# Values' weights without sign by ScalarE, and row maxima of two neighbouring banks in one operation

**Trace summary.** How to read it: one execution, slowest core, us unless ns; L and a number is a source line. 1 busy time by engine, 2 the same in 40 slices (tenths; PEclk the granted TensorE clock), 3 DMA queues, 4 the chain that set the end, 5 groups by cost and what they waited for, 6 DMA issues and landing times.

```text
span 1050.3 us, 26710 instructions
## 1 busy us (share of the span) xinstructions
PE 1001.6 (95%) x10372; PEld 788.4 (75%) x10372; DVE 911.0 (87%) x1544; ACT 790.9 (75%) x992; POOL 744.0 (71%) x623
## 2 busy tenths in 40 slices
PE   4798999999999999999999999999999989999997
PEld 2465787877778877787877778787887857878776
DVE  7795999999999999999999999997857668888887
ACT  4575777877777787877778777877788678878885
POOL 3686898989889898989989899898878680000000
PEclk9996999999999999999999999999999999999999
DMA  8498162634537153453715445272830533134100
GB/s 216 167 278 178 30 151 43 137 85 84 125 59 152 41 129 94 75 129 66 141 48 121 107 62 141 55 137 50 216 124 29 212 90 73 26 66 67 24 11 11
DMA packets 141072, 106.37 MB, mean 101 GB/s; under 512 B 112361, under 2 KB 116978, under 8 KB 140178
## 3 DMA queue, kind: packets, MB, share of 16 engines
q1 hardware_dynamic: 140946, 104.67, 42.8%
HBM read 36.28 MB, written 17.89 MB: 52 GB/s over the span
## 4 chain that ended last, share of the span: by engine, by line
PE 39%; POOL 31%; issue 19%; DVE 7%; ACT 3%; DMA 1%; POOLq 0%; SPq 0%; DVEq 0%; ACTq 0%
POOL prob_lo L481 26%; PE psB L1174 5%; PE psA L1198 4%; PE psA L1201 4%; POOL qk L1010 4%; PE psA L1410 3%; PE psB L1426 3%; PE psB L1428 3%; PE psA L1412 3%; PE psA L1411 3%; PE psB L1427 3%; PE psB L1228 2%; DVE mxp L607 2%; PE psB L1230 2%; PE psB L1232 2%
## 5 line engine op out<-in xcount | busy, mean ns | idle before, releaser
L481 POOL TENSOR_TENSOR prob_lo<-prob,prob_hi 128x512 f16<-128x512 f32 x468 | 551.7, 1202 | 63.7 <-ACT prob L875 59.5
L874 ACT ACTIVATE prob_hi<-psA 128x1024 f16<-128x1024 f32 (+1 forms) x288 | 281.7, 978 | 153.9 <-PE psA L1201 83.8
L607 DVE TENSOR_REDUCE mxp<-psB 128x1 f32<-128x512 f32 (+3 forms) x640 | 347.8, 600 | 23.2 <-PE psB L1179 11.3
L875 ACT ACTIVATE prob<-psA 128x1024 f32<-128x1024 f32 (+1 forms) x288 | 280.9, 975 | 0.0
L1198 PE MATMUL psA<-Qx,Kx 69*128 69x512 f32 (+3 forms) x640 | 240.8, 381 | 2.7 <-ACT prob L875 1.9
L1228 PEld LDWEIGHTS psB<-v,prob_hi 128*128 128x128 f16 x2176 | 200.2, 96 | 57.5 <-issue 27.7
L1228 PE MATMUL psB<-v,prob_hi 128*128 128x65 f16 x2176 | 234.2, 193 | 8.2 <-POOL prob_lo L481 6.5
L1230 PE MATMUL psB<-v,prob_hi 128*128 128x64 f16 x2176 | 233.1, 195 | 0.0
L1232 PE MATMUL psB<-v,prob_lo 128*128 128x65 f16 x2176 | 231.5, 191 | 0.0
L1201 PE MATMUL psA<-Ql,Kl 128*128 128x512 f32 (+3 forms) x640 | 230.0, 369 | 0.0
L1174 PE MATMUL psB<-Kx,Qx 68*128 68x512 f32 (+3 forms) x640 | 207.1, 413 | 2.1 <-DVE mxp L607 0.6
(11 more groups left out here) (188 smaller groups left out, 1442.1 us busy)
## 6 DMA issues: line engine op xcount, KB each, us to landing
Kl<-qk_parts SPq DMA_DIRECT2D x128, 128.0 KB, 2.9
Ql<-qk_parts SPq DMA_DIRECT2D x64, 192.0 KB, 3.3
Kx<-qk_parts SPq DMA_DIRECT2D x64, 128.0 KB
v<-v_scratch SPq DMA_DIRECT2D x32, 256.0 KB, 5.7
att_scratch<-att SPq DMA_DIRECT2D x14, 512.0 KB, 4.2
Qx<-qk_parts SPq DMA_DIRECT2D x32, 192.0 KB
v_scratch<-prob_hi SPq DMA_DIRECT2D x16, 256.0 KB, 2.5
v_scratch<-prob_lo SPq DMA_DIRECT2D x16, 256.0 KB, 2.7
```

The lines of the kernel that those rows point to most:

```text
L481: engine.tensor_tensor(strip(prob_lo, h, j), prob[:, j % (2 * NP), c0:c1], strip(prob_hi, h, j), ALU.subtract).then_inc(s_pl[low_by(h, j)], 1)
L607: red = dve.tensor_reduce(mxp[:, qt, k0 // TB:k0 // TB + 1], ring(k)[:, col:col + w], AX.X, ALU.max)
L874: act.activation(prob_hi[:, 2 * n:2 * n + 2, :].rearrange("p a b -> p (a b)")[:, c0:c1], scores, ACT.Exp)
L875: act.activation(prob[:, 2 * (p % NP):2 * (p % NP) + 2, :].rearrange("p a b -> p (a b)")[:, c0:c1], scores, ACT.Exp).then_inc(s_exp, 1)
```

**Timings so far.**

| | before |
|---|---|
| median of 3 runs | 1053.55 us (1051.83 to 1054.58) |
| the profiled execution | 1052.14 us, span 1050.3 us |
| TensorE matmuls busy | 1001.6 us, 95% |
| TensorE weight loads busy | 788.4 us, 75% |
| VectorE busy | 911.0 us, 87% |
| ScalarE busy | 790.9 us, 75% |
| GpSimd busy | 744.0 us, 71% |
| the chain that ended last | PE 39%, POOL 31%, issue 19%, DVE 7%, ACT 3% |

**Computes.**

```python
h = _layernorm(x, axis=-1) * (1 + ca) + sa
qkv = jnp.einsum('bsd,dhf->bshf', h, w_qkv) + b_qkv        # 16 heads, f = 3 * 64
q, k, v = jnp.split(qkv, 3, axis=-1)
q = q * cos + _rotate_half(q) * sin
k = k * cos + _rotate_half(k) * sin
scores = jnp.einsum('bhqd,bhkd->bhqk', q, k) / jnp.sqrt(jnp.float32(f))
scores = scores + alibi[None]
scores = jnp.where(causal == 0, -1000000000.0, scores)
weights = jax.nn.softmax(scores, axis=-1)
attn = jnp.einsum('bhqk,bhkd->bqhd', weights, v)
x = x + ga * (jnp.einsum('bshd,hdm->bsm', attn, w_out) + b_out)
h = _layernorm(x, axis=-1) * (1 + cb) + sb
x = x + gb * experts(h)                                    # 8 experts, relu, hidden 512, gated
```

**Modification.** The values' weights without sign are made by ScalarE (with the function Abs), between the second and the third block of the input, and the rounding of these weights moves there with it, from behind the first block. TensorE runs the first projection ahead of the bound, and VectorE the rotation terms of that block ahead of the bound's reduction. GpSimd fills the table of maxima earlier, and rounds the alibi rows after the remainders of the input. Where two neighbouring maxima banks hold one full segment each, both are in one step, don't wrap round the ring, and go to places of the table that are one apart in the row or the block, one reduction over both replaces two: of the 34 banks of a head these are 3 and 4, 9 and 10, 16 and 17, 19 and 20, 21 and 22, 24 and 25, 27 and 28, 30 and 31.

```diff
--- before.py
+++ after.py
@@ -87,6 +87,24 @@
     RING_AT.append(list(range(len(RING), len(RING) + len(_new))))
     RING += _new
 assert len(RING) % NR == 0 and NPAIR % NP == 0
+
+
+
+
+def reductions():
+    m = 0
+    while m < NM:
+        n, step = 1, 0
+        if m + 1 < NM and (m + 1) % NR and any({m, m + 1} <= set(entries) for entries in RING_AT) and \
+                len(MAXES[m]) == len(MAXES[m + 1]) == 1:
+            (qt, k0, _, _, _), (next_qt, next_k0, _, _, _) = MAXES[m][0], MAXES[m + 1][0]
+            step = (next_qt - qt) * NB + (next_k0 - k0) // TB
+            n = 2 if step in (1, NB) else 1
+        yield m, n, step
+        m += n
+
+
+REDUCTIONS = list(reductions())
 
 
 def ring_before(k, projecting, projected):
@@ -368,6 +386,7 @@
         s_bd = sem("value_bound")
         s_bvo = sem("value_bias_projected")
         s_wvh = sem("value_weights_high")
+        s_wva = sem("value_weights_without_sign")
         s_wvl = sem("value_weights_low")
         s_ld_wo = sem("output_weights_loaded")
         s_ga = sem("gates_quantised")
@@ -570,8 +589,7 @@
             link(dve.tensor_scalar(spread_row, ones[:], bound, None, ALU.mult))
             first_scale(2)
             first_scale(3)
-            dve.wait_ge(s_ld_wv, 16)
-            link(dve.scalar_tensor_tensor(wv_abs, wv_f, -1.0, wv_f, ALU.mult, ALU.max), "bound")
+            mark["bound"] = n[0]
 
             def rope(g, b, bank):
                 t = slice(b * TB, (b + 1) * TB)
@@ -597,15 +615,25 @@
                 dve.tensor_tensor(qk_parts[g.par][:, 1, t], qk[:, t], qk_parts[g.par][:, 0, t],
                                   ALU.subtract).then_inc(s_lo, 1)
 
-            def reduce_bank(g, k):
-                m = RING[k][1]
-                wait(dve, s_mm, g.count(NM, m + 1))
-                if m == 0:
-
-                    wait(dve, s_m, g.count(1, 0))
-                for qt, k0, w, col, _ in MAXES[m]:
-                    red = dve.tensor_reduce(mxp[:, qt, k0 // TB:k0 // TB + 1], ring(k)[:, col:col + w], AX.X, ALU.max)
-                red.then_inc(s_red, 1)
+            def reduce_banks(g, entries):
+
+                at = {RING[k][1]: k for k in entries if RING[k][0] == "max"}
+                for m, n, step in REDUCTIONS:
+                    if m not in at:
+                        continue
+                    bank = 1 + at[m] % NR
+                    wait(dve, s_mm, g.count(NM, m + n))
+                    if m == 0:
+                        wait(dve, s_m, g.count(1, 0))
+                    if n > 1:
+                        qt, k0, _, _, _ = MAXES[m][0]
+                        kb = k0 // TB
+                        to = mxp[:, qt:qt + n, kb] if step == NB else mxp[:, qt, kb:kb + n]
+                        red = dve.tensor_reduce(to, psB[:, bank:bank + n, :], AX.X, ALU.max)
+                    else:
+                        for qt, k0, w, col, _ in MAXES[m]:
+                            red = dve.tensor_reduce(mxp[:, qt, k0 // TB:k0 // TB + 1], psB[:, bank, col:col + w], AX.X, ALU.max)
+                    red.then_inc(s_red, n)
 
             def maxima(g):
                 wait(dve, s_red, g.count(NM, NM))
@@ -679,11 +707,11 @@
                         for b in range(NB - 1):
                             if BLOCK_END[b] // 2 + (not PARTED[BLOCK_END[b] // 2]) == p:
                                 normalise(h, b)
-                    for k in RING_AT[p] if index(h) or p >= AHEAD else ():
+                    if maximum and (index(h) or p >= AHEAD):
+                        reduce_banks(h.plus(1), RING_AT[p])
+                    for k in RING_AT[p]:
                         kind, n = RING[k]
-                        if kind == "max" and maximum:
-                            reduce_bank(h.plus(1), k)
-                        elif kind == "turn" and maximum:
+                        if kind == "turn" and maximum:
                             negate(h.plus(1), k)
                         elif kind == "proj" and projecting:
                             rope(h.plus(3), n, ring(k))
@@ -706,12 +734,12 @@
             first = Head(0, 0)
             dve.wait_ge(s_mod, 2)
             link(dve.tensor_tensor(hTl[:, 0:TB], qk[:, 0:TB], hTh[:, 0:TB], ALU.subtract), "hTl")
+            dve.wait_ge(s_ld_tab, 16 * (len(bias_loads) + len(table_loads)))
+            rope(first, 0, psB[:, 2, :])
             dve.wait_ge(s_bd, 1)
             link(dve.tensor_reduce(vscale[:, 0:1], psV[:].rearrange("p a b -> p (a b)"), AX.X, ALU.max))
             link(dve.tensor_scalar(vscale[:, 1:2], vscale[:, 0:1], 1e-30, 2.0 ** -15, ALU.max, ALU.mult))
             link(dve.reciprocal(vscale[:, 2:3], vscale[:, 1:2]), "scale")
-            dve.wait_ge(s_ld_tab, 16 * (len(bias_loads) + len(table_loads)))
-            rope(first, 0, psB[:, 2, :])
 
             dve.wait_ge(s_set, POOL_MAXIMA)
             for step in range(STEPS):
@@ -726,14 +754,12 @@
                                              ALU.subtract).then_inc(s_vcopy_v, 1)
                 for g, b in at_step(FIRST_ROPE_AT, step):
                     rope(first, b, psB[:, (b + 2) % NB, :])
-                for e in firsts(step):
-                    reduce_bank(first, e)
+                reduce_banks(first, firsts(step))
             maxima(first)
 
             negate(first, RING.index(("turn", 0)))
             for p in range(AHEAD):
-                for k in RING_AT[p]:
-                    reduce_bank(first.plus(1), k)
+                reduce_banks(first.plus(1), RING_AT[p])
             for j in (0, 1):
                 if low_by(first, j) == 0:
                     weights_low(dve, first, j)
@@ -916,7 +942,9 @@
                                scale=modc[:, 1:2]).then_inc(s_mod, 1)
                 if b == 0:
                     weights_high(first)
+                elif b == 1:
                     act.wait_ge(s_ld_wv, 16)
+                    act.activation(wv_abs, wv_f, ACT.Abs).then_inc(s_wva, 1)
                     act.copy(wv_hi, wv_f).then_inc(s_wvh, 1)
             weights_high(first.plus(1))
             act.wait_ge(s_bd, 1)
@@ -1048,16 +1076,16 @@
             pool.tensor_copy(eye16[:], eye[:])
             pool.tensor_copy(maskq[:], masks[:, 0, :])
             pool.tensor_copy(maskk[:], masks[:, 1, :]).then_inc(s_set, 1)
+            pool.memset(mxp[:], -3.0e38).then_inc(s_set, 1)
             projection_weights_low(first)
             pool.wait_ge(s_wvh, 1)
             pool.tensor_tensor(wv_lo, wv_f, wv_hi, ALU.subtract).then_inc(s_wvl, 1)
-            pool.wait_ge(s_ld_ext, 16)
-            pool.tensor_copy(Ql[:, 1, :], stage[:, T:2 * T]).then_inc(s_alibi, 1)
-            pool.memset(mxp[:], -3.0e38).then_inc(s_set, 1)
             for b in range(1, NB):
                 c = slice(b * TB, (b + 1) * TB)
                 pool.wait_ge(s_mod, 2 * (b + 1))
                 pool.tensor_tensor(hTl[:, c], qk[:, c], hTh[:, c], ALU.subtract).then_inc(s_xl, 1)
+            pool.wait_ge(s_ld_ext, 16)
+            pool.tensor_copy(Ql[:, 1, :], stage[:, T:2 * T]).then_inc(s_alibi, 1)
             for b in range(NB):
                 sum_block(first, b)
                 if b:
@@ -1275,15 +1303,16 @@
 
             def bound_values():
                 pe.wait_ge(s_v0, mark["bound"])
+                pe.wait_ge(s_wva, 1)
                 for c in range(2):
                     mm = pe.matmul(psV[:, c, :], spread_row, wv_abs[:, c * TB:(c + 1) * TB],
                                    start=True, stop=True)
                 mm.then_inc(s_bd, 1)
 
             first = Head(0, 0)
-            bound_values()
             pe.wait_ge(s_v0, mark["hTl"])
             project(first, 0, psB[:, 2, :])
+            bound_values()
             pe.wait_ge(s_wvh, 1)
             pe.wait_ge(s_wvl, 1)
             pe.wait_ge(s_v0, mark["scale"])
```

**Forecast.** VectorE was taken as fullest (518.0 of 550 us), though little of the chain ending last is its. About 2 us from reductions and around 1 us at the start, together about 3.5 of 1053.55, gave 1050.0 us, range 1044 to 1055.

**After the run.** About level: a run takes 0.36% more time than it did.

The kernel became slightly slower: 1058.08 us median (1056.68 to 1059.45, 7 runs) against 1054.58 (1051.80 to 1055.56, 7 runs) of the kernel before, a ratio of 1.0036 with a 95% interval of 1.0022 to 1.0051. The profiled execution took 1059.45 us with a span of 1057.7 us. The two profiled executions lie 7.3 us apart and the medians 3.5, since the one of before was near its fastest and the one of after is its slowest. What follows is therefore measured inside the spans, where the difference repeats from head to head.

A forecast was written before the change was run, and what follows sets the result against it.

The forecast's parts named there:

- how much of VectorE's saved time comes through: Heads' row-maximum reductions: 10 to 15% of VectorE's 17 us saved should reach the end, about 2 us.
- what the pairing costs: Heads' paired banks: TensorE might wait for a pair to free its first bank; 7 us named, not in the sum.
- The size: Heads' reductions: 128 of 640 operations go, each with an estimated fixed part of 0.135 us, 17 us of VectorE time.
- The share: Heads' reductions: some 10 to 15% of the 17 us should come through, about 2 us.
- a way to slower: Heads' pairs: TensorE waits about 0.54 us for 13 of 128, 7 us; about 1057 us; slower by over 0.3% 0.14.
- 1 us gained at the start: Start of the run, where the chain runs through the maxima reductions: around 1 us gained.
- The opening: Opening 30 us: about 2.0 + 1.2 - 1.7 us on the chain, counted as 0.5 to 1.5 us gained.
- its first step: Opening, VectorE's rescale of 3.14 us: moving GpSimd's subtraction away may take about 2 us from VectorE's chain.

**Why the prediction was wrong.**

The forecast was a gain of about 3.5 us (1050.0 us, range 1044 to 1055, chance of over 0.3% faster 0.46); measured was a loss, 1058.08 against 1054.58 us. The main cause is the pairing of the banks late in each head (24 and 25, 27 and 28, 30 and 31 of 34), which stand in a ring of three buffers between TensorE and VectorE. With only those three pairs in, and the five early ones out, the kernel took 1057.73 us and each head, from its last maxima operation to the next head's, 45.94 us; with only the five early ones in it took 1054.24 us and each head 45.62, as before (45.63; the kernel before took 1054.78 us beside these). The new opening alone took 1053.14 us, which is no measurable difference.

**Two steps failed: how much of VectorE's saved time comes through, and what the pairing costs, which the sum put at nothing.** In place of about 3 us gained in the reductions, nothing came through, and each of the twelve heads in the middle lost 0.30 us, 3.7 us together.

First the gain. The forecast took 128 removed operations to save 0.135 us each, 17 us in all, and let 10 to 15% of it reach the end. Both factors were too high.

- The size. An operation on one bank lasts 0.68 us, but neighbours start 0.60 us apart: the tail of one overlaps the next. Three in a row lasted 1.87 us, a pair and a single took 1.80 (398.31 to 400.11). So a pair saves 0.07 us, 9 us in all, and not the difference of the durations. The Trainium skill, "Vector Engine (DVE) Microarchitecture Reference", section 5.2, gives a fixed cost of about 75 ns per instruction after the overlap in the queue, measured on instructions back to back; the traces here agree with 0.07 us a merged pair.
- The share. Nothing came through. A stretch of one head on VectorE in the kernel before,

```profile
391.38 1.28 DVE L607 TENSOR_REDUCE mxp<-psB 128x1 f32<-128x512 f32 x2
392.57 0.82 DVE L481 TENSOR_TENSOR prob_lo<-prob,prob_hi 128x512 f16<-128x512 f32 x1
393.32 1.87 DVE L607 TENSOR_REDUCE mxp<-psB 128x1 f32<-128x512 f32 x3
395.12 1.59 DVE L597 TENSOR_TENSOR qk_parts<-qk,qk_parts 128x512 fp32r<-128x512 f32 x1
396.63 1.87 DVE L607 TENSOR_REDUCE mxp<-psB 128x1 f32<-128x512 f32 x3
```

and after:

```profile
396.36 1.21 DVE L632 TENSOR_REDUCE mxp<-psB 128x2 f32<-128x1024 f32 x1
397.50 0.89 DVE L500 TENSOR_TENSOR prob_lo<-prob,prob_hi 128x512 f16<-128x512 f32 x1
398.31 1.22 DVE L632 TENSOR_REDUCE mxp<-psB 128x2 f32<-128x1024 f32 x1
399.44 0.67 DVE L635 TENSOR_REDUCE mxp<-psB 128x1 f32<-128x512 f32 x1
400.04 1.66 DVE L615 TENSOR_TENSOR qk_parts<-qk,qk_parts 128x512 fp32r<-128x512 f32 x1
401.62 1.21 DVE L632 TENSOR_REDUCE mxp<-psB 128x2 f32<-128x1024 f32 x1
```

The subtraction behind each pair lasts 0.07 us longer (0.89 for 0.82, 1.66 for 1.59), and from 391.38 to the last group it is 5.25 us before and 5.26 after. Against the start of this stretch the second subtraction starts 0.06 us earlier than before (3.68 for 3.74) and ends 0.01 later, so the saving is swallowed there. GpSimd works through nearly all of it in both kernels; what holds the subtractions is not shown. That five pairs alone left the head at 45.62 us says the same of the whole head.

**The cost was named in the forecast, as a way to slower with about 1057 us at its end, but left out of the sum; slower by over 0.3% had a chance of 0.14.** It said that a pair starts when its second bank is scored and frees the first 0.54 us later, with a loss when TensorE waits for it. Late in the head VectorE is behind and TensorE does wait. TensorE's weight loads for the maxima banks 27 and 28, 29 to 31, in the kernel before:

```profile
397.44 0.19 PEld L1174 LDWEIGHTS psB<-Kx,Qx 68*128 68x128 f32 x1
397.96 0.19 PEld L1174 LDWEIGHTS psB<-Kx,Qx 68*128 68x128 f32 x1 [0.33 <-DVE mxp L607]
399.60 0.30 PEld L1174 LDWEIGHTS psB<-Kx,Qx 68*128 68x128 f32 x2
400.30 0.19 PEld L1174 LDWEIGHTS psB<-Kx,Qx 68*128 68x128 f32 x1 [0.41 <-DVE mxp L607]
```

and after:

```profile
402.89 0.30 PEld L1202 LDWEIGHTS psB<-Kx,Qx 68*128 68x128 f32 x2 [0.32 <-DVE mxp L632]
404.75 0.19 PEld L1202 LDWEIGHTS psB<-Kx,Qx 68*128 68x128 f32 x1
405.17 0.30 PEld L1202 LDWEIGHTS psB<-Kx,Qx 68*128 68x128 f32 x2 [0.23 <-DVE mxp L632]
```

Before, bank 27 was scored while VectorE still reduced 25, and TensorE waited only for 28. After, 27 and 28 both stand behind the pair 24/25: set against the `mx<-mxp` with which the maxima before them ended (360.13 and 365.05), bank 27 comes at 37.84 us instead of 37.31, bank 29 at 39.70 instead of 39.47. TensorE did not wait longer in the trace's account (0.32 against 0.33 us, and from 150 to 700 us its loads for the maxima waited 11.3 us for reductions against 15.8 before); what it lost is the overlap, one bank's scoring of 0.23 us that used to lie inside VectorE's time. A count of waits can't show that, only the order can. With banks 25 and 26 merged in place of 24/25 and 27/28, and 30/31 as in the change, so that bank 28 must wait for 26 as well, TensorE stood for 0.83 us at bank 28, each head took 46.12 us and the kernel 1061.90.

The other part, as far as the order shows it, is the late start, on VectorE. Before, it went through 27 to 31 without a pause,

```profile
398.97 3.07 DVE L607 TENSOR_REDUCE mxp<-psB 128x1 f32<-128x512 f32 x5
401.96 0.74 DVE L583 SCALAR_TENSOR_TENSOR qk<-psB,bqk_sb,cs 128x512 f32<-128x512 f32 x1
```

and after it pauses before 29 (0.17 us) and before the last pair (0.10), which needs bank 31 with its mask:

```profile
403.90 1.22 DVE L632 TENSOR_REDUCE mxp<-psB 128x2 f32<-128x1024 f32 x1
405.29 0.69 DVE L635 TENSOR_REDUCE mxp<-psB 128x1 f32<-128x512 f32 x1 [0.17 <-PE psB L1202]
406.08 1.23 DVE L632 TENSOR_REDUCE mxp<-psB 128x2 f32<-128x1024 f32 x1
407.22 0.74 DVE L601 SCALAR_TENSOR_TENSOR qk<-psB,bqk_sb,cs 128x512 f32<-128x512 f32 x1
```

From bank 27 to the rotation term it is 2.99 us before and 3.32 after. Taking the last pair apart brought the head from 45.93 to 45.79 us, which leaves 0.16 of the 0.30 us with the two pairs before it. The runs part the loss by pair; that these two shares are the late release and the late start is read from the order and not shown. As for the size: the forecast let one pair in ten wait 0.54 us, 7 us in all, and took 3.5 us of gain off it; the trace has about 0.30 us in each of the twelve heads and 4.6 us over the fifteen from the first `mx<-mxp` to the last (679.55 to 684.19), and no gain. That its 1057 us came near the measured 1058.08 is in part luck.

**A longer operation beside GpSimd is not the cause.** The low part of a projected block that VectorE makes just behind the last maxima lasts 0.68 us in each of the twelve heads before, and 1.6 to 1.8 us in eight of them after. But four heads of the kernel after have it at 0.68 us, and they took 45.88 to 45.91 us, hardly less than the 45.94 to 45.96 of most others:

```profile
181.49 0.68 DVE L615 TENSOR_TENSOR qk_parts<-qk,qk_parts 128x512 fp32r<-128x512 f32 x1
...
227.41 1.79 DVE L615 TENSOR_TENSOR qk_parts<-qk,qk_parts 128x512 fp32r<-128x512 f32 x1
```

So it carries some 0.05 of the 0.30 us at most. With the last pair apart it is short in every head, so of the 0.14 us put down to that pair, 0.10 to 0.14 are its own.

**The first head loses most.** From the last value tile's remainder to the first head's `mx<-mxp` it was 8.84 us before (78.74 to 87.58) and 11.01 after (79.23 to 90.24). TensorE's granted clock was 1.00 from 48 to 80 us in both, with its matmuls busy for 28.95 and 28.16 of these 32 us; from 80 to 84 us it was 0.62 and 0.67, and from 84 to 100 us 0.50, the 1.2 GHz level. So most banks of this stretch take about twice as long to score (matmuls of 512 columns follow each other at 0.43 us instead of 0.23) and VectorE's operations don't. After:

```profile
83.59 1.23 DVE L632 TENSOR_REDUCE mxp<-psB 128x2 f32<-128x1024 f32 x1 [1.35 <-PE psB L1202]
84.73 0.68 DVE L635 TENSOR_REDUCE mxp<-psB 128x1 f32<-128x512 f32 x1
86.33 1.22 DVE L632 TENSOR_REDUCE mxp<-psB 128x2 f32<-128x1024 f32 x1 [0.92 <-PE psB L1207]
88.68 1.53 DVE L635 TENSOR_REDUCE mxp<-psB 128x1 f32<-128x384 f32 x4 [1.13 <-PE psB L1207]
```

The two engines take turns: VectorE stands for 1.35, 0.92 and 1.13 us, where it stood for 0.60 and 0.53 before. In the four kernels that have the pair 30/31 on top of others (the change, its pairs with the old opening, the three late pairs only, 25/26 and 30/31) this stretch is 10.0 to 11.0 us; in the four without it 8.3 to 9.2. So in this stretch it is the pair 30/31 that costs; each kernel has one trace. The forecast had counted 1 us gained at the start from just these operations.

**The opening was right in its first step and wrong in what it is worth.** It was to gain 0.5 to 1.5 us: VectorE's rescale to shrink by 2 us once GpSimd's subtraction moves away, 1.2 us to leave VectorE, 1.7 us of projection to come ahead of the bound. The rescale did go from 3.14 to 1.11 us, and the bound's reduction came 2.1 us earlier, against 1.5 by the sum of these three. The Trainium skill, "SBUF — State Buffer", section "SBUF: two separate sides", says that a VectorE operation in a 2-port mode and a GpSimd one lock each other out of a shared pair of ports; this trace agrees, with 3.14 us beside GpSimd and 1.11 us without it. The first value tile was 1.0 us ahead with the whole change and 2.2 with the opening alone (29.28 against 31.49). But the tiles behind it don't keep that. With the opening alone 0.67 us was left at the last one (78.07 against 78.74), and with the old opening and the pairs alone the last one came at 77.83, ahead of both. The granted clock between 40 and 48 us was also lower with the opening alone. From 32 to 40 us, ahead of its fall, TensorE's matmuls were busy for 4.87 of 8 us before and for 4.70 with the opening alone. Before,

```profile
40.00:44.00 4.00, 3.32 (x8) 2.19 (x9) 3.30 (x4) 2.08 (x4) 2.96 (x3) 0.57 0.34 131
44.00:48.00 4.00, 3.30 (x14) 2.18 (x12) 2.48 (x2) 3.89 (x6) 1.92 (x2) 1.00 0.77 223
```

and with the opening alone:

```profile
40.00:44.00 4.00, 2.72 (x7) 2.17 (x8) 2.28 (x2) 1.63 (x2) 3.67 (x3) 0.50 0.37 141
44.00:48.00 4.00, 3.32 (x12) 2.37 (x11) 1.47 (x2) 3.56 (x6) 0.34 (x1) 0.81 0.80 194
```

The clock of this stretch differs from one execution to another (between 40 and 48 us it is 1.00 throughout in three of the other profiles), so how much of the lost lead is due to it stays open; the whole, 1053.14 against 1054.78 us at a ratio of 0.9980 to 1.0011, is not settled finer than that. A gain of up to 0.2%, such as the forecast's 0.5 to 1.5 us, is neither shown nor excluded.

What also stays open is the price of the last pair by itself: it was measured on top of the pairs 24/25 and 27/28 (0.14 us a head), not alone.

**What to carry to other kernels.**

A ring of few buffers between a fast producer and a slower consumer works because each buffer is handed back on its own. One operation over two buffers halves the hand-overs: it starts with the later buffer and returns both at its end. So look for the places where the producer already waits: here the merges there cost 0.30 us a head, and the five merges elsewhere cost nothing in it. What a merged operation saves is the distance between the starts of two neighbours against its own (here 0.07 us a pair), not the difference of the durations (0.135); and with an engine 94% busy but hardly on the chain that ended last (VectorE had 7% of it), even that did not arrive here.

**What the runs showed of the hardware beyond what was expected.**

Removing 129 instructions left VectorE's busy time where it was (911.0 and 912.7 us). Part of the reason is a single operation: the low part of a projected block (line 597 before, 615 after) went from 70.0 to 81.5 us over 56 executions, and 9.8 of these 11.5 us lie in the nine long ones just behind a head's last maxima. Behind those of the head looked at here it lasted 1.81 us, where GpSimd's sum of a rotated block started at 365.17 with it at 365.19:

```profile
365.19 1.81 DVE L615 TENSOR_TENSOR qk_parts<-qk,qk_parts 128x512 fp32r<-128x512 f32 x1
```

In the kernel that leaves banks 30 and 31 apart it lasted 0.69 us in the same place, where it started at 405.86 and GpSimd's sum at 405.96:

```profile
405.86 0.69 DVE L615 TENSOR_TENSOR qk_parts<-qk,qk_parts 128x512 fp32r<-128x512 f32 x1
```

In another head of the kernel after it lasted 0.68 us with the two starts 0.01 us apart (181.49, GpSimd's at 181.48). So a shift of 0.1 us or less of one engine against the other went with a change of 1.1 us in the length of an operation.
